# Stores issued by ScalarE, and the first pixels loaded behind the tenth load

**Profiler page.** How to read it: one execution, slowest core, us unless ns; L and a number is a source line. 1 busy time by engine, 2 the same in 40 slices (tenths; PEclk the granted TensorE clock), 3 DMA queues, 4 the chain that set the end, 5 groups by cost and what they waited for, 6 DMA issues and landing times.

```text
span 736.9 us, 14302 instructions
## 1 busy us (share of the span) xinstructions
PE 630.1 (86%) x5738; PEld 260.6 (35%) x5738; DVE 683.8 (93%) x554; ACT 573.9 (78%) x702; POOL 574.0 (78%) x421
## 2 busy tenths in 40 slices
PE   1897989899999988998999898888888888989991
PEld 0333333333433333333333333333333333333330
DVE  6797999999999999999999999999999999999863
ACT  6776988888889888888888787887787877888630
POOL 6887889888888898888888887777977778897500
PEclk9998999999999999999999999999999999999997
DMA  9997999999999999999999999999999999999987
GB/s 357 423 404 261 380 422 427 425 427 429 427 428 428 429 429 428 430 430 429 430 430 430 426 425 429 424 425 426 425 417 427 426 419 406 423 417 424 427 336 270
DMA packets 31346, 303.53 MB, mean 412 GB/s; under 512 B 6768, under 2 KB 13232, under 8 KB 14128
## 3 DMA queue, kind: packets, MB, share of 16 engines
q1 hardware_dynamic: 31136, 302.48, 98.3%
q10 hardware_dynamic: 144, 0.13, 0.1%
HBM read 151.60 MB, written 150.99 MB: 411 GB/s over the span
## 4 chain that ended last, share of the span: by engine, by line
DVE 40%; DMA 39%; issue 9%; PE 4%; SPq 4%; POOL 1%; ACT 0%; DVEq 0%; POOLq 0%; ACTq 0%
DMA x_out<-x_sb 33%; DVE x_sb L501 21%; DVE strip_max L462 17%; DMA pixels<-x_in 4%; DMA x_sb<-x_in 2%; SPq L231 2%; SPq L233 1%; PE c_ps L613 1%; PE ab_ps L573 1%; POOL sums L307 1%; PE ab_ps L590 1%; PE ab_ps L601 1%; DVE tapw L494 1%; DVE tapsel L489 1%; SPq L236 0%
## 5 line engine op out<-in xcount | busy, mean ns | idle before, releaser
L501 DVE SCALAR_TENSOR_TENSOR x_sb<-c_ps,zbias,x_sb 128x1536 f32<-128x1536 f32 x190 | 342.1, 1801 | 7.3 <-PE c_ps L613 7.3
L462 DVE TENSOR_REDUCE strip_max<-x_sb 128x3 f32<-128x1536 f32 x192 | 332.5, 1735 | 0.3 <-DMA x_sb<-x_in 0.3
L307 POOL TENSOR_TENSOR sums<-sums,x_sb 128x1152 f32<-128x1152 f32 x120 | 317.2, 2644 | 13.2 <-POOL sums L307 0.4
L374 ACT ACTIVATE squares<-x_sb,ref 128x2304 bf16<-128x2304 f32 x128 | 282.5, 2207 | 22.1 <-DMA x_sb<-x_in 20.3
L613 PE MATMUL c_ps<-fields,tapw 32*128 32x384 f32 x1520 | 182.5, 533 | 16.8 <-DVE x_sb L501 15.2
L307 POOL TENSOR_TENSOR sums<-x_sb 128x1152 f32<-128x1152 f32 x60 | 159.8, 2663 | 42.4 <-DMA x_sb<-x_in 42.4
L573 PE MATMUL ab_ps<-x_sb,w_fold 128*32 128x480 f32 (+2 forms) x1536 | 159.0, 540 | 15.3 <-ACT fields L410 13.4
L398 ACT ACTIVATE f_sb<-ab_ps,fbias 128x480 f32<-128x480 f32 (+1 forms) x192 | 118.3, 633 | 63.2 <-PE ab_ps L573 58.6
L590 PE MATMUL ab_ps<-f_sb,stw 128*32 128x392 f32 x1152 | 139.4, 497 | 4.1 <-ACT f_sb L398 4.1
L601 PE MATMUL ab_ps<-s_sb,const_sb 32*128 32x384 f32 x1152 | 136.5, 485 | 5.7 <-ACT s_sb L405 5.6
L613 PEld LDWEIGHTS c_ps<-fields,tapw 32*128 32x128 f32 x1520 | 65.0, 184 | 84.6 <-DVE x_sb L501 82.8
(11 more groups left out here) (54 smaller groups left out, 222.8 us busy)
## 6 DMA issues: line engine op xcount, KB each, us to landing
x_out<-x_sb SPq DMA_DIRECT2D x60, 2304.0 KB, 22.0
x_sb<-x_in SPq DMA_DIRECT2D x50, 2304.0 KB, 16.7
x_sb<-x_in SPq DMA_DIRECT2D x24, 1152.0 KB, 18.0
x_out<-x_sb SPq DMA_DIRECT2D x12, 768.0 KB, 10.9
x_sb<-x_in SPq DMA_DIRECT2D x6, 768.0 KB, 8.4
const_sb<-const_in SPq DMA_DIRECT2D x1, 352.5 KB, 10.6
const_sb<-const_in ACTq DMA_DIRECT2D x1, 128.0 KB, 5.0
w_sb<-w_in SPq DMA_DIRECT2D x1, 64.0 KB, 10.8
```

The costliest lines, as they stand in the source:

```text
L307: nc.gpsimd.tensor_tensor(to, quarter(h, 0) if j == 1 else to, quarter(h, j), ALU.add).then_inc(summed, 1)
L374: nc.scalar.activation(squares[:], half(h)[:, j * QPIX:(j + 1) * QPIX], ACT.Square, bias=ref[:, m:m + 1], scale=-1.0, accum_out=stats_of(m ...
L462: nc.vector.tensor_reduce(strip_max[:, p, :], blocks, AX.XY, ALU.max).then_inc(maxed, 1)
L501: nc.vector.scalar_tensor_tensor(part, c_banks(h, g)[:, :, 0:GPIX], zbias[:], part, ALU.add, ALU.add).then_inc(c_added, 1)
```

**Old kernel.**

| | before |
|---|---|
| time, median of 3 | 739.31 us |
| the profiled execution's own time | 738.8 us |
| its span | 736.9 us |
| granted TensorE clock, mean | 0.988 |
| busy share DVE / PE / ACT / POOL | 93% / 86% / 78% / 78% |
| DMA | 303.53 MB, mean 412 GB/s |
| one of DVE's adds (L501) / strip maxima (L462), three each in a full step | 1,801 / 1,735 ns |
| last chain: DVE / DMA / issue / PE / SP's queue | 40% / 39% / 9% / 4% / 4% |

**Computes.**

```python
# x: (32, 128, 96, 96) float32; Cm = 32
v  = groupnorm(x, G=32)                      # groups of 4 channels, over 4*96*96 values
f  = relu(conv1x1(v, w1) + b1)               # 128 -> 32 channels
pooled = v.reshape(N, C, 3, 32, 3, 32).max(axis=(3, 5))
g  = relu(conv1x1(pooled, w1) + b1)
W  = wk[:, None, None] * g[:, None] + bk     # for each image and channel pair, 3x3
y  = conv3x3_per_image(f, W) + b_adap        # sums over the 32 channels of f
x + conv1x1(y, w_fuse) + b_fuse              # 32 -> 128 channels
```

**Patch.** ScalarE issues the stores: at its step `t`, behind `take_f(t)`, that of half `t - 2`, and after its last step those of the last two halves, each in three groups (`GROUPED` 4 becomes 2). SP issues the load of the first pixels behind the load of half 9, and from then on only loads, each of which waits for the store of its own slot. `REFS` 3 becomes 4, so the fourth image's reference value also comes from its slot.

```diff
--- before.py
+++ after.py
@@ -40,7 +40,7 @@
 
 
 GROUPS = 3
-GROUPED = 4
+GROUPED = 2
 GPIX = CPIX // GROUPS
 
 
@@ -55,7 +55,7 @@
 EARLY = 4
 
 
-REFS = 3
+REFS = 4
 
 BOX = TAPS
 KILL = -(2.0 ** 126)
@@ -235,14 +235,9 @@
                 else:
                     sp.dma_start(half(h), dram(x_d, h)).then_inc(x_loaded[h % SLOTS], 16)
 
-            def store(h):
-                sp.wait_ge(c_added, GROUPS * (h + 1))
-                sp.dma_start(dram(out_d, h), half(h)).then_inc(x_stored[h % SLOTS], 16)
-
-            def store_group(h, g):
-                sp.wait_ge(c_added, GROUPS * h + g + 1)
-                to = dram(out_d, h).rearrange("p (q w) -> p q w", q=CHUNKS)[:, :, g * GPIX:(g + 1) * GPIX]
-                sp.dma_start(to, group(h, g)).then_inc(x_stored[h % SLOTS], 16)
+            def load_pixels():
+                with nc.allow_non_contiguous_dma(reason="the first pixel of each image"):
+                    sp.dma_start(pixels[:], x_d.rearrange("n p w -> p n w")[:, :, 0]).then_inc(pixels_loaded, 16)
 
             for h in range(HALVES):
                 for j in range(3):
@@ -255,20 +250,11 @@
             sp.dma_start(tapsel[:], tapsel_d).then_inc(w_loaded, 16)
             for h in range(HALVES, SLOTS - 1):
                 load(h)
-            with nc.allow_non_contiguous_dma(reason="the first pixel of each image"):
-                sp.dma_start(pixels[:], x_d.rearrange("n p w -> p n w")[:, :, 0]).then_inc(pixels_loaded, 16)
             sp.wait_ge(totalled, HALVES)
             load(SLOTS - 1)
-
-            for h in range(STEPS - GROUPED):
-                store(h)
-                if h == 0:
-                    load(SLOTS)
-                elif 1 < h and h - 1 + SLOTS < STEPS:
-                    load(h - 1 + SLOTS)
-            for h in range(STEPS - GROUPED, STEPS):
-                for g in range(GROUPS):
-                    store_group(h, g)
+            load_pixels()
+            for h in range(SLOTS, STEPS):
+                load(h)
             for h in range(STEPS - SLOTS, STEPS):
                 sp.wait_ge(x_stored[h % SLOTS], stored(h))
 
@@ -405,6 +391,15 @@
                 nc.scalar.activation(s_sb[rows], ab_ps[rows, 3, 0:SW].rearrange("p (r w) -> p r w", w=FW),
                                      ACT.Copy).then_inc(st_ready, 1)
 
+            def store(h):
+                act.wait_ge(c_added, GROUPS * (h + 1))
+                nc.scalar.dma_start(dram(out_d, h), half(h)).then_inc(x_stored[h % SLOTS], 16)
+
+            def store_group(h, g):
+                act.wait_ge(c_added, GROUPS * h + g + 1)
+                to = dram(out_d, h).rearrange("p (q w) -> p q w", q=CHUNKS)[:, :, g * GPIX:(g + 1) * GPIX]
+                nc.scalar.dma_start(to, group(h, g)).then_inc(x_stored[h % SLOTS], 16)
+
             def take_fields(t):
                 act.wait_ge(b_summed, t + 1)
                 nc.scalar.activation(fields[t % 2][:].rearrange("p (c w) -> p c w", c=PIECES),
@@ -424,6 +419,8 @@
                 if ahead and t % HALVES == 1:
                     total(t + AHEAD - 1)
                 take_f(t)
+                if t >= 2:
+                    store(t - 2)
                 if t + AHEAD < STEPS:
                     square(t + AHEAD, 0)
                 take_st(t)
@@ -432,6 +429,9 @@
                 if t + AHEAD < STEPS:
                     square(t + AHEAD, 1)
                 take_fields(t)
+            for h in range(STEPS - GROUPED, STEPS):
+                for g in range(GROUPS):
+                    store_group(h, g)
 
         @block.vector
         def _(dve):
```

**Outcome.** Change in run time: +0.91%.

| | before | after |
|---|---|---|
| time, median of 4 runs each | 739.04 us (738.39 to 740.60) | 745.58 us (744.49 to 747.78) |
| ratio after to before | | 1.0091, 95% interval 1.007 to 1.0112 |
| the profiled execution's own time / its span | 738.8 / 736.9 us | 745.3 / 743.5 us |
| DVE / PE / ACT / POOL busy | 93 / 86 / 78 / 78% | 92 / 85 / 77 / 77% |
| mean granted TensorE clock | 0.988 | 0.980 |

What follows compares the result with a forecast made beforehand. It took the kernel as bounded nearly equally by DVE (until about 415 us) and DMA at 428 GB/s, ending when the DMA does. From 739.3 us it took 6 (first gap) and 2 (last load), added 1 (split stores): 732 us, range 724.5 to 740.

Steps and rivals of the forecast that it cites:

- The last load lands a little earlier: 2 us: End of the kernel: loads no longer stand behind a younger store, so the last load lands earlier, worth 2 us.
- I expect 6 us of the first gap back: 40 to 80 us, where the DMA lacked 9.6 us of work by rate: 6 us return, some of it paid again.
- the second hole: 68 to 76 us, 214 GB/s, 4 us: load ten is issued only at 73.31 us, when the first store has landed.
- PE passes step two about 3 us earlier: Step two: with four references made from loaded slots, PE passes about 3 us earlier and load nine fills the first hole.
- ScalarE's issues hide: Steady state: a store costs ScalarE about 0.5 us of issue a step, which should hide as it is 78% busy.
- The forecast's way to be slower: ScalarE's issues stall, delaying DVE 0.8 us a step beyond 0.6 us of slack: about 750 us; slower had chance 0.15.
- About 732: Whole kernel: the sum 739.3 - 6 - 2 + 1, about 732 us.
- the 1 us for fewer split stores: End of the kernel: fewer split stores, issued only after the last fields, cost about 1 us.
- The idle time of DVE after 56 us: From 56 us on: DVE's own idle time, about 17 us, is not the limit.

**Why the prediction was wrong.**

The change made the kernel 6.5 us slower (739.0 to 745.6 us) where 732 us had been forecast, with a range of 724.5 to 740 and 15% for slower.

**The main cause.** With stores on ScalarE's queue and loads on SP's, a DMA engine that has work from both takes one packet of each in turn. The last four loads are given in two parts, with packets of 9,216 bytes against the stores' 18,432. From 634 to 640 us both queues moved 101 packets, and the loads had 32.5% of the engines' time. Over 630 to 680 us the loads had 44%, so a third is not their mean share. But the trace has sixteen landing times for each load, read here as one piece on each DMA engine; a load has landed only when the last piece has, and the engine that was furthest behind still had both queues to serve. It alternated one for one from 683.6 to 687.1 us, 0.35 us for a load's packet and 0.69 us for a store's. Sixteen such pairs, one engine's share of a half, take 16.6 us; that it alternated so before 683.6 us is worked out from this, since the trace does not name the engines.

Loads landed 16.9 us apart instead of 11.2, the last at 691.7 us instead of 684.1, although fifteen of its sixteen pieces had landed by 678.4 us (677.8 before). The end follows the last landing by 52 to 53 us in both kernels. With those loads given whole the changed kernel took 732.1 us, with the late stores cut to 9,216 bytes as well it took 731.7 us, and with the loads given whole in the kernel before, where one queue holds everything, 740.5 us against 739.8. So 13.5 to 14 us hang on the two queues' packets being of unequal size.

The Trainium skill, "DMA: Bandwidth & Descriptors", section "Queues, rings and completion order", says that each DMA engine round-robins between its queue rows at the granularity of packets. The trace agrees, with the profile's packets, each a row of the transfer, as the unit: four packets of the load and three of the store in strict turn from 683.6 to 687.1 us.

**"The last load lands a little earlier: 2 us."** This is the step that failed, with its sign: it landed 7.6 us later. The premise, that loads no longer stand behind a younger store, was right. The last load was given 13.5 us earlier (654.2 against 667.7 us). But the forecast had no term for the time from issue to landing, which rose from 16.4 to 37.5 us. In two queues a load gets a share, and here the share depended on the form of the other queue's transfers. The diff left `PARTED = 4` untouched, and the forecast never asked what the cut loads would meet. With equal packets the step holds: the last load landed 3.6 us earlier than before with the loads whole and 2.1 us with the stores cut.

**"I expect 6 us of the first gap back."** Right. The rate in 40 to 80 us rose from 325 to 405 GB/s, 7.5 us of transfers; 391 GB/s, 6.2 us, with the loads whole. Which part does it was misjudged, for the forecast laid it to the pixels' new place: with only the pixels moved the rate was 332 GB/s, and with only the stores moved (and the last loads whole) 376. With the stores alone the second hole was filled, and that of the pixels remained, only later: 158 GB/s from 60 to 66 us. It takes both for the first loads, the pixels and the stores to run beside one another. Nor did the early gain shorten the changed kernel, since its end hung on the last loads.

**"PE passes step two about 3 us earlier."** Right for step two, where DVE was now busy 8.00 of 8 us in 52 to 60 us (5.08 before). But the pixels ran beside the first stores and landed 40.4 us after their issue, at 80.4 us, so step 4 waited for them: in the profile of the changed kernel DVE was busy for only 1.94 of 4 us from 80 to 84 us. With the last loads whole they landed 34.5 us after their issue, and DVE had no such gap (11.97 of 12 us busy from 76 to 88 us). The stall was not tried alone, but it had not put the kernel behind: up to 640 us DVE had been busy for 616.25 us in the changed kernel, 613.94 with the last loads whole and 610.42 before.

**ScalarE's issues hide.** Right: an issue took 0.34 us (0.5 forecast), DVE was busy for the same 99.7 of 100 us from 300 to 400 us, and in both kernels the chain's strip maxima (DVE) recur every 21.12 us, that is every two steps, up to 406 us. The forecast's way to be slower, stalls of ScalarE's issues, did not occur. It was slower by a way that the forecast did not name.

**"About 732."** With equal packets the rest of the change measures 732.1 and 731.7 us, so the sum as a whole comes out for equal packets. That is in part luck: its terms are not separate. The span of the kernel with the loads whole is 5.5 us shorter than before, 3.6 us up to the last landing and 1.9 us behind it, so the 6 us of early transfers and the 2 us of the last load are largely one gain, and the 1 us for fewer split stores was not measured alone. The missing term was 13.5 us. The idle time of DVE after 56 us, which the forecast put at about 17 us, was 18.9 us up to 690 us and 41.4 us to the end; nothing in the sum hung on it.

The profiles show where the lead was lost. At 640 us the changed kernel was 5.8 us of DVE work ahead of the kernel before; all of that and 6.6 us of span were lost in the last 100 us. ScalarE waits for the late loads before it can finish a step (longest first: us in total, times, longest), from 640 to 700 us in the kernel before:

```profile
ACT squares L374 <- DMA x_sb<-x_in: 1.9, 2, 1.3
```

and in the changed kernel:

```profile
ACT squares L360 <- DMA x_sb<-x_in: 11.1, 3, 4.5
```

Steps that wait for loads make no stores, so the store queue ran dry and the engines with it: 28 GB/s from 685 to 690 us, while the last load was still on its way. The DMA share of 0.07 there is that of about one engine in sixteen. One piece in sixteen came late before the change too: the last load's last piece landed 6.4 us after the fifteenth before, 13.3 us in the changed kernel, 3.9 us with the loads whole and under 0.1 us with the stores cut. Why one engine falls behind was not tested and is open. In the two kernels with equal packets the last load took 19.6 and 19.0 us.

TensorE's granted clock fell as well in the changed kernel, to 0.83 from 640 to 660 us and 0.82 from 640 to 690 us (a mix of its two levels, 1.2 and 2.4 GHz; 1.00 before), while TensorE waited for the late loads. It came with the waits: with equal packets it was 1.00 again in both kernels. What it added within these steps was not measured apart; what follows the last landing took 51.8 us against 52.8 before.

**What to carry to other kernels.**

When transfers that shared one queue are spread over two, compare the bytes in one packet (the contiguous row) on each side, above all where one side is cut for early use: while both queues have work the shares go by packets, and the loads that end the chain may be the ones cut. Follow the last load's landing rather than the mean rate, for here the span was that landing plus 48 to 53 us in all four kernels in which it was read, and the landing is that of the last of sixteen pieces: from 640 to 660 us the loads had 49% of the engines' time in the slow kernel too. A hole in the rate was filled where work was ready on another queue; reordering within a single queue only moved it. Choose the window by where the packets stand: a hole that leaves a fixed window has not gone.

**What the runs showed of the hardware.**

- With equal packets, loads and stores had 45 to 55% each (640 to 656 us, two kernels); at 9,216 against 18,432 bytes, 101 packets each and 32.5 to 67.3% of the time from 634 to 640 us. The total rate was 425 to 429 GB/s in these windows.
- An engine with work in both queues took one packet of each in turn, 0.35 us for 9,216 bytes and 0.69 us for 18,432 (683.6 to 687.1 us of the changed kernel).
- Of a load's sixteen pieces one landed late: 6.4 us behind the fifteenth before, 13.3 us after, for the last transfer of the last half.
- 4,096 single pixels with no store beside them cost a hole of about 4 us of transfers: 204 GB/s over 8 us before, and 158 GB/s over 6 us with the stores alone on ScalarE's queue, where none was yet given. With the stores on their own queue the pixels took longer to land: 34.5 to 40.4 us against 23.8 in the new place, 35.7 against 30.4 in the old.
- A store given by ScalarE took 0.34 us of its queue and no stall was seen, although a store then took up to 41.8 us, four steps, to land; SP's stores had taken 0.33 to 0.70 us (50 to 110 us).
